# Writing the self-attention keys to memory from ScalarE's queue instead of SyncE's

### What does this kernel compute?

```python
q, k, v = jnp.split(jnp.einsum('bnc,fc->bnf', x, qkv_w), 3, axis=-1)
q, k = l2norm(q), l2norm(k)          # then split into 16 heads of 8, each scaled by 1/sqrt(8)
attn = jnp.einsum('bhnd,bhkd->bhnk', q, k) / temperature
attn = jax.nn.softmax(attn, axis=-1)
out = jnp.einsum('bhnk,bhkd->bhnd', attn, v)
x = _layernorm(x + proj(out))
...
x = _layernorm(x + cross_attention(x, ctx))
x = _layernorm(x + experts(x))
```

### What does the change do?

The helper that writes three pieces moves out of SyncE's program and takes the queue as an argument. SyncE still writes the queries' three pieces at its step `A1.qkT`. The keys' three pieces are issued by ScalarE, in ScalarE's own turn at the step `A1.qsin`, after waits for the split (`spa_ok`) and for the previous read (`qs_in`). All six still add to `pa_out`, and the read still waits for all six. The cross-attention's writes stay on SyncE.

```diff
+        def write_parts(queue, dst, Sp, which, rows, name):
+
+            for at, n, first in rows:
+                src = Sp[:, first, which, :].unsqueeze(1).broadcast_to([P, n, NT]) if which else Sp[:, first:first + n, 0, :]
+                queue.dma_start(dst[which, at:at + n].rearrange("w p t -> p w t"), src).then_inc(s[name], 16)
...
             def q_k_out(b):
                 wait(sp, "qs_in", b * 32)
                 wait(sp, "spa_ok", b + 1)
-                for which, rows in ((0, Q_ROWS), (1, K_ROWS)):
-                    write_parts(parts_a, SpA, which, rows, "pa_out")
+                write_parts(sp, parts_a, SpA, 0, Q_ROWS, "pa_out")
...
+            def keys_out(b):
+                wait(act, "qs_in", b * 32)
+                wait(act, "spa_ok", b + 1)
+                write_parts(act, parts_a, SpA, 1, K_ROWS, "pa_out")
...
             turns({
-                ("A1", "qkv"): qkv_out, ("A1", "qkT"): qkT_out, ("A1", "vcp"): values, ("A1", "shT"): shifts,
+                ("A1", "qkv"): qkv_out, ("A1", "qkT"): qkT_out, ("A1", "qsin"): keys_out, ("A1", "vcp"): values, ("A1", "shT"): shifts,
```

More of the change, by code:

```diff
@@ L353, in wait_rows @@
             wait(eng, name, 16 * (past - first))
+        Q_ROWS = ((0, 3, 0), (3, 2, 0), (5, 1, 0))
+        K_ROWS = ((0, 3, 0), (3, 2, 1), (5, 1, 2))
+        def write_parts(queue, dst, Sp, which, rows, name):
+            for at, n, first in rows:
+                src = Sp[:, first, which, :].unsqueeze(1).broadcast_to([P, n, NT]) if which else Sp[:, first:first + n, 0, :]
+                queue.dma_start(dst[which, at:at + n].rearrange("w p t -> p w t"), src).then_inc(s[name], 16)
         @block.sync
@@ L376, in _ @@
             load(b2_row[:, :, :].rearrange("p e c -> p (e c)"), b2.rearrange("e c -> (e c)").partition_broadcast(P), "bias_in")
[L378 to L385, removed]
             def stack(parts, which):
@@ L427, in cross_parts @@
                 wait(sp, ready, b + 1)
-                write_parts(parts_b, SpB, which, rows, done_out)
+                write_parts(sp, parts_b, SpB, which, rows, done_out)
                 wait(sp, "z_ok", b * 2)
```

### Where does the old version spend its time?

How to read it: one execution, slowest core, us unless ns; L and a number is a source line. 1 busy time by engine, 2 the same in 40 slices (tenths; PEclk the granted TensorE clock), 3 DMA queues, 4 the chain that set the end, 5 groups by cost and what they waited for, 6 DMA issues and landing times.

```text
span 347.9 us, 8292 instructions
## 1 busy us (share of the span) xinstructions
PE 241.5 (69%) x3348; PEld 176.3 (51%) x3349; DVE 204.1 (59%) x578; ACT 125.5 (36%) x286; POOL 76.5 (22%) x135
## 2 busy tenths in 40 slices
PE   3101868747789986899778999724787377999850
PEld 1000123321367664567566787613676237989850
DVE  6500955469665778677598646456333363758770
ACT  2200035610198443674313876400434123444320
POOL 6201406026010000220000110003000020567682
PEclk9999999955599999999898999975568769999995
DMA  3996946787016735117624102442000003582800
GB/s 99 412 291 106 365 149 221 178 155 145 9 33 158 139 85 94 34 36 164 134 68 75 33 5 78 77 98 55 2 2 4 0 15 87 145 306 56 270 6 0
DMA packets 28021, 38.18 MB, mean 110 GB/s; under 512 B 4439, under 2 KB 22085, under 8 KB 26832
## 3 DMA queue, kind: packets, MB, share of 16 engines
q1 hardware_dynamic: 23920, 25.50, 31.1%
q0 software_dynamic: 4064, 12.16, 9.6%
HBM read 25.46 MB, written 12.59 MB: 109 GB/s over the span
## 4 chain that ended last, share of the span: by engine, by line
PE 38%; DVE 18%; issue 15%; POOL 10%; DMA 8%; ACT 7%; SPq 1%; POOLq 0%; DVEq 0%; ACTq 0%
DVE negm L811 6%; PE SB L1127 5%; PE SB L1123 4%; POOL out L572 4%; DMA KS<-parts_a 4%; PE SA L1034 4%; PE MA L1064 3%; PE MB L1001 3%; PE MA L1013 3%; PE SA L1052 3%; PE MA L1001 3%; PE SB L1146 2%; PE MB L1158 2%; DVE negm L881 2%; DMA parts_a<-SpA 2%
## 5 line engine op out<-in xcount | busy, mean ns | idle before, releaser
L811 DVE TENSOR_REDUCE negm<-SA 128x2 bf16<-128x512 f32 x64 | 41.6, 686 | 21.1 <-PE SA L1034 19.5
L1034 PE MATMUL SA<-KS,QS 96*128 96x256 bf16 x128 | 32.4, 356 | 29.3 <-DMA KS<-parts_a 20.3
L630 ACT ACTIVATE P<-SA 128x512 f32<-128x512 f32 x64 | 35.0, 600 | 2.9 <-PE SA L1052 1.6
L588 ACT ACTIVATE Sb<-SB 128x512 bf16<-128x512 f32 x32 | 19.0, 598 | 44.8 <-PE SB L1127 44.6
L1034 PEld LDWEIGHTS SA<-KS,QS 96*128 96x128 bf16 x128 | 9.6, 109 | 48.1 <-DVE negm L811 25.2
L1127 PE MATMUL SB<-Z,ErS 128*128 128x32 bf16 x768 | 31.5, 194 | 2.5 <-issue 2.5
L531 POOL TENSOR_TENSOR rs<-ve,half 128x2 f32<-128x2 f32 x8 | 5.7, 710 | 121.7 <-DVE ve L769 121.7
L881 DVE TENSOR_REDUCE negm<-MB 128x4 bf16<-128x512 bf16 x32 | 22.0, 688 | 16.9 <-PE MB L1001 16.9
L1123 PE MATMUL SB<-Z,KS 128*128 128x32 bf16 x768 | 27.2, 179 | 4.6 <-DVE Z L859 4.1
L1123 PEld LDWEIGHTS SB<-Z,KS 128*128 128x128 bf16 x768 | 24.5, 98 | 7.4 <-DVE Z L859 4.6
L1127 PEld LDWEIGHTS SB<-Z,ErS 128*128 128x128 bf16 x768 | 26.7, 102 | 2.6 <-issue 2.6
(11 more groups left out here) (198 smaller groups left out, 482.0 us busy)
## 6 DMA issues: line engine op xcount, KB each, us to landing
sorted_x<-P2b POOLq DMA_DIRECT2D x4, 1161.0 KB, 11.6
w_sb<-in_w POOLq DMA_DIRECT2D x8, 512.0 KB, 7.2
KZ<-parts_b SPq DMA_DIRECT2D x8, 384.0 KB, 5.6
QZ<-parts_b SPq DMA_DIRECT2D x8, 384.0 KB, 5.5
w_sb<-in_w POOLq DMA_DIRECT2D x8, 256.0 KB, 4.1
QS<-in_w SPq DMA_DIRECT2D x4, 512.0 KB, 3.7
QZ<-in_w SPq DMA_DIRECT2D x7, 256.0 KB, 4.0
parts_a<-SpA SPq DMA_DIRECT2D x8, 192.0 KB, 2.8
```

What stands on the lines that cost most here:

```text
L588: return a.activation(dst, src, ACT.Copy)
L630: a.activation(P1[:, grp % 2, kt, 2 * i:2 * i + 2, :].rearrange("p h t -> p (h t)"), SA[:, kt, :], ACT.Exp).then_inc(s["exp1"], 1)
L811: v.tensor_reduce(out=negm1[:, qt, 2 * hp:2 * hp + 2], in_=SA[:, u % 2, :].rearrange("p (h k) -> p h k", h=2), axis=AX.X, op=ALU.max, nega ...
L1034: last = mm(SA[:, u % 2, i * NT:(i + 1) * NT], QS[0:96, h, qt * P:(qt + 1) * P], KS[0:96, h, :], start=True, stop=True)
```

### How long did it take before?

| | before |
|---|---|
| time, median of 3 (lowest to highest) | 350.65 us (347.27 to 351.02) |
| the profiled execution: time, span | 349.6 us, 347.9 us |
| mean granted TensorE clock | 0.88 |
| busy: TensorE, VectorE, ScalarE, GpSimd | 69%, 59%, 36%, 22% |
| share of the chain that ended last: read of `KS` from `parts_a` | 4% |
| the same: write of `parts_a` from `SpA` | 2% |

### What was predicted before the run?

The prediction took the kernel as bound by chains of small steps across TensorE, VectorE, ScalarE and DMA, in fixed order. Terms 4.5 + 3.5 + 1 - 1 gave 8 us, taken as 7.5: 358 us, range 351.5 to 364.

### Faster or slower?

Slower: a run takes 3.2% more time than it did.

The changed kernel takes 362.06 us (median of 10, 358.92 to 366.38), the kernel before 351.27 us beside it (median of 10, 347.27 to 356.40). The ratio is 1.0318, with a 95% interval of 1.0253 to 1.0383: slower, by 10.8 us between the medians. The profiled execution has a span of 360.6 us instead of 347.9; the profiled execution of the kernel before lies 1.7 us under that kernel's median, so the two profiles lie further apart than the medians.

A forecast was written before the change was run, and what follows sets the result against it.

The forecast's parts named there:

- Batch 1, forecast plus 4.5: ScalarE stops after copying qkT for the keys' split and three issues; exponentials resume near 61.0, 4.8 us late: plus 4.5 us.
- the strongest way to the other side: TensorE and VectorE have other work during ScalarE's stop; only shorter issue counts, 2 us each in batches 0 and 1: 347 us.
- Batch 2, forecast plus 3.5: Keys' writes stand behind an exponential, landing about 114.2; the read goes 4 us later, TensorE's scores follow: plus 3.5 us.
- Batch 3, forecast plus 1: The same place in ScalarE's order costs about 1.5 us of later exponentials; counted as plus 1 us.
- Batch 0, forecast minus 1: Three of SyncE's six writes go away; the issue is on the chain, and 1 us of the 2 is counted as gained.

### Why was the prediction right, and where a term was off?

The forecast was 358 us, slower, from a sum of about 8 us; 362.1 was measured, 10.8 us more than before and inside the range of 351.5 to 364. The main cause of the loss is that ScalarE takes its work in a fixed order, and the keys' writes were put into it where they hold up exponentials that TensorE waits for (batch 1) and where they leave too late for the read (batch 2). With batch 1's keys alone moved the kernel took 4.9 us more than the kernel before, with batch 2's alone 5.6 us more, together 10.5 of the 10.8; with all keys still on ScalarE's queue but in turns where it had time, 2.9 us more. The single differences are uncertain by some us (the 95% intervals are 0.8 to 3.1% and 1.0 to 3.1% for the two single moves, -0.2 to 2.2% for the other turns, 2.5 to 3.8% for the change); that the two single moves add up so closely is partly chance.

- **Batch 1, forecast plus 4.5.** The step was that ScalarE stops from the copy of the transposed queries and keys until the third issue. It measured 5.1 us, from that copy to the end of the batch's row maxima. The exponentials resumed at 60.6 us where 61.0 was forecast. With the wait kept and the issues left to SyncE the stretch lost 2.8 us; the issues are the other 2.2. TensorE took up nothing else: it was busy for 0.06 us of the 4 us from 56 to 60, against 3.62 before. That is also why the strongest way to the other side, work at hand that hides the stop, didn't come about: TensorE's own order is fixed too, and its next steps needed those exponentials.
- **Batch 2, forecast plus 3.5.** This term was mis-sized. The late issue and landing were right: the read started 3.7 us later after SyncE's first write (10.0 against 6.3). TensorE took up batch 2's scores 3.3 us later, close to the forecast. What was left out is the clock after the longer wait. TensorE idled for 3.1 us until the keys landed, where it had idled for 0.4, and from about 128 us the granted clock was 0.50 for some 3 us, 1.2 GHz instead of 2.4; the projection and the weighing that came then took 1.06 and 1.78 us instead of 0.61 and 1.08, 1.15 us more in all. The term came to 4.6 us in the changed kernel and 4.7 with batch 2's keys moved alone. In the kernel before and in the three variants whose keys landed sooner the clock held at 1.00 through this place. That the wait brought the clock down is argued from this, two kernels against four; no run held the clock alone.
- **Batch 3, forecast plus 1.** The step was that ScalarE's issues put off its next exponentials by about 1.5 us. It came to 0.3 us, no more than the stretch varies between kernels in which SyncE still writes batch 3's keys (32.9 to 34.1 us; the change had 33.4): the split was ready and the read was not held up (4.4 us after the first write in both).
- **Batch 0, forecast minus 1.** The step was that 1 of the 2 us by which the issues end earlier reaches the read. It missed: the read came at 26.20 us against 26.27, and batch 1 0.4 us earlier, while the three variants in which SyncE still wrote all six pieces in batch 0 had the read at 25.7 to 26.3 us and differed by 0.7 us at batch 1. So no gain is shown. The issues ended about 2 us earlier, but the chain's write took 8.4 us to land instead of 6.4, so the issues did not set when the last write landed. This agrees with the Trainium skill, "DMA: Bandwidth & Descriptors", section "Issuing engines are not separate DMA queues", which says that issuing on several engines saves only the sequencer's time to start the transfers.
- **Luck in the sum.** The gain in batch 0 and the loss in batch 3 were forecast as minus 1 and plus 1, and both came to nearly nothing; the two misses cancel.
- **Not in the forecast.** In the profiled execution 1.1 us more came between batch 1 and batch 2, and 2.5 us ahead of the experts. In both stretches half clock lay over work that had run at full clock before: it lasted to about 107 us instead of 97, and the last 64 weighing matmuls of the cross-attention took 3.67 us instead of 2.00. The kernel with the keys in other turns also had the 1.1 us, without the stop in batch 1, and none of the profiles of the four variants had the 2.5 us (their stretches took 94.8 to 96.4 us, where the kernel before took 95.9 and the change 98.4). These 3.6 us come from one profiled execution of the changed kernel; whether they are a steady cost of the change stays open.

That ScalarE's queue works strictly in order is stated by the Trainium skill, "TensorE: Matmul & The Clock Gate", section "Architectural detail: the array is 16× 32×32, not 1× 128×128", as a strict FIFO. The trace agrees: no exponential passed the waiting issue in 4.71 us. It is an order of starting work and not of finishing it: in batch 2 the first issue began at 115.19 us, before the exponential that stands ahead of it in the program began to run at 115.40.

### What carries over to other kernels?

A DMA issue on a computing engine costs that engine its issue time and every wait that stands ahead of it. Before moving one, look in the timeline of the engine that is to issue it: what follows at that turn and who waits for it, whether the data is ready by then, and whether the transfer still lands before its reader could start. A free turn a few instructions away can be worth the whole difference: here 2.9 us more than before, within the noise, instead of 10.8. And price a new wait of TensorE by more than its length, if the trace shows the clock lower after such waits.

### What did the hardware show that was not expected?

Single issues of the same pieces cost the same on both engines: 377, 491 and 1039 ns (least, median, most) on SyncE's queue, 366, 512 and 1100 ns on ScalarE's. The median landing of the 192 KB pieces was 3.7 us from SyncE and 3.3 from ScalarE, of the 128 KB pieces 3.6 and 3.5, of the 64 KB pieces 3.8 and 4.0. In the kernel before, with all six from SyncE, the medians were 2.8, 2.8 and 2.7 us: the pieces landed later after their issue on both queues, so neither queue is the slower one, but issuing on two did not speed up the landing.

An idle time of 3.0 to 3.1 us in TensorE was followed by a granted clock of 0.50 in both kernels that had it at this place. In batch 1 longer ones were not: with the change TensorE waited 5.20 us until 61.26 us, and the clock granted from 60 to 76 us stayed at 1.00; with batch 1's keys alone moved it waited 5.28 us, and the clock stayed at 1.00 until 74 us. Nor was an equal one: with ScalarE only waiting for the split TensorE waited 3.02 us, and the clock stayed at 1.00 until 72 us. So the length of one idle time alone doesn't tell, in this case, whether the clock falls after it.
